# Where sequence 0's second stage runs in a loop of state-space scans

**Profiler page.** The page is one execution under the profiler, slowest core; times in us unless marked ns, Lnnn a source line. Parts: engine busy times, 40 slices in busy tenths (PEclk is TensorE's granted clock), DMA queues, the critical chain, the costliest instruction groups (busy, mean ns, idle before and its releaser), DMA issues.

```text
span 120.9 us, 1700 instructions; the slowest of 8 cores (118.8 to 120.9 us)
## 1 busy us (share of the span) xinstructions
PE 90.7 (75%) x519; PEld 55.4 (46%) x522; DVE 99.7 (82%) x163; ACT 62.8 (52%) x191; POOL 77.7 (64%) x105
## 2 busy tenths in 40 slices
PE   6569996943999676799359889983992697789470
PEld 4247885511674242263113354650871454448170
DVE  0582898999967999999999999845999789999900
ACT  4444775599173957356872434444256654234161
POOL 2601645994959887779877773289926632685941
PEclk9986999997556999557985555899999559999999
DMA  3894120001110000000000000000000000000011
GB/s 95 108 273 160 47 51 0 5 11 46 33 43 0 3 8 0 0 0 0 0 0 0 0 0 5 0 0 0 3 0 0 0 3 0 5 0 0 0 41 46
DMA packets 3513, 2.98 MB, mean 25 GB/s; under 512 B 688, under 2 KB 3248, under 8 KB 3504
## 3 DMA queue, kind: packets, MB, share of 16 engines
q1 hardware_dynamic: 3504, 2.87, 9.5%
HBM read 1.82 MB, written 0.26 MB: 17 GB/s over the span
## 4 chain that ended last, share of the span: by engine, by line
DVE 36%; PE 34%; issue 11%; ACT 7%; POOL 5%; DMA 4%; SPq 1%; POOLq 1%; DVEq 0%
PE bank L1017 33%; DVE hh L790 9%; DVE bank L782 6%; DMA mat<-in_mats 4%; DVE hp L931 3%; ACT av L469 3%; DVE hn L933 3%; POOL rstd L350 2%; DVE ham L913 2%; DVE hv L909 1%; DVE xn L890 1%; DVE xsc L886 1%; POOL ve L348 1%; DVE rec L865 1%; DVE hri L918 1%
## 5 line engine op out<-in xcount | busy, mean ns | idle before, releaser
L340 POOL TENSOR_TENSOR pp<-hh,crep 128x512 f32<-128x512 f32 x31 | 39.3, 1271 | 13.6 <-DVE hh L790 12.2
L790 DVE TENSOR_TENSOR_SCAN hh<-av,bank 128x512 f32<-128x512 f32 x32 | 38.6, 1208 | 0.0
L469 ACT ACTIVATE av<-bank,asc 128x255 f32<-128x255 f32 x64 | 26.8, 474 | 19.5 <-PE bank L1017 19.1
L1017 PE MATMUL bank<-du,sel 96*128 96x256 bf16 x104 | 20.8, 334 | 11.5 <-DVE hh L790 11.5
L782 DVE TENSOR_TENSOR bank<-bank,brep 128x512 f32<-128x512 f32 x32 | 21.8, 681 | 5.0 <-PE bank L1017 4.9
L1017 PEld LDWEIGHTS bank<-du,sel 96*128 96x128 bf16 x104 | 9.5, 113 | 25.6 <-DVE hh L790 15.4
L1017 PE MATMUL bank<-pp,red 128*32 128x256 f32 x128 | 13.4, 516 | 0.0
L1017 PE MATMUL bank<-idle 128*128 128x512 bf16 (+1 forms) x39 | 9.9, 390 | 1.3 <-DVE idle L714 1.2
L1017 PE MATMUL bank<-x2T,wmix 128*128 128x128 f32 (+1 forms) x36 | 8.2, 379 | 2.1 <-ACT x2T L582 2.1
L1017 PEld LDWEIGHTS bank<-x2T,wmix 128*128 128x128 f32 x36 | 6.1, 221 | 4.1 <-ACT x2T L582 2.9
L1017 PEld LDWEIGHTS bank<-idle 128*128 128x128 bf16 x42 | 4.6, 112 | 4.1 <-DVE idle L714 1.2
(11 more groups left out here) (161 smaller groups left out, 181.4 us busy)
## 6 DMA issues: line engine op xcount, KB each, us to landing
du<-part SPq DMA_DIRECT2D x24, 32.0 KB, 1.9
mat<-in_mats SPq DMA_DIRECT2D x1, 640.0 KB, 7.8
wq<-in_wq SPq DMA_DIRECT2D x1, 560.0 KB, 6.6
out_rows<-yo SPq DMA_DIRECT2D x4, 64.0 KB, 1.5
first<-in_first SPq DMA_DIRECT2D x1, 229.0 KB, 3.2
mat<-in_mats SPq DMA_DIRECT2D x1, 128.0 KB, 4.8
first<-in_first SPq DMA_DIRECT2D x1, 128.0 KB, 4.7
mat<-in_mats SPq DMA_DIRECT2D x1, 64.0 KB, 3.3
```

What stands on the lines that cost most here:

```text
L340: nc.gpsimd.tensor_tensor(seqs(pp[i % NH][:, :]), seqs(hh[i % NH][:, :]), slots(crep, i), ALU.mult).then_inc(read_g, 1)
L469: ins = nc.scalar.activation(a[:, k, 1:SEQ], dt[:, k, 1:SEQ], ACT.Exp, scale=asc[:, g:g + 1])
L790: nc.vector.tensor_tensor_scan(hh[i % NH][:, :], av[i % NB][:, :], bank[U_BANK[i % NU_BANK]][:, :], 0.0, ALU.mult, ALU.add).then_inc(state ...
L1017: return nc.tensor.matmul(o, lhsT, rhs, start=start, stop=stop, **kw)
```

**Old kernel.**

| what | value |
| --- | --- |
| measured time, median of 3 (lowest to highest) | 123.0 us (121.93 to 123.2) |
| the profiled execution's own time; its span on the slowest core | 122.7 us; 120.9 us |
| spans of the 8 cores | 118.8 to 120.9 us |
| busy share: VectorE, TensorE, GpSimd, ScalarE | 82%, 75%, 64%, 52% |
| start to start of two scans of VectorE, from 58.95 to 70.91 us | 1.71 us |
| last scan ends (VectorE) | 73.2 us |
| the last item's read starts (VectorE) | 73.46 us |
| gate product of sequence 0 starts (TensorE) | 76.62 us |
| first norm of sequence 1 starts on GpSimd | 79.46 us |

**Computes.**

```python
x = layernorm(x + scan(x))            # h = exp(A dt) h + (dt x) b ;  y = sum_n h c + D x
x = layernorm(x + fourier(x))         # two DFTs and a sparse weight: linear in the row
x = layernorm(x + rwkv(x))            # k, v, r = products of mixed rows; exp(k), two decayed
                                      # sums along time, their quotient, times sigmoid(r), times Wo
x = layernorm(x + fp4_ffn(x))         # blockwise 4-bit rounding, gate, up, silu, down
```

**Modification.** The norms and the Fourier rows of sequence 0 move up by one to three items. The transposition, the key product and the value product of sequence 0 move on TensorE from behind the last spread to items 26, 27 and 28 of the loop. The clamp, the two decayed sums, the key-value multiplication and the denominator move on VectorE from behind the last scan to the places behind scans 26, 28 and 29, and ScalarE's parts of them to items 26, 29 and 31. The inverse and the gate product of sequence 0 stay behind the loop. The last batches of each sequence are summed four items behind the reads instead of five.

```diff
--- before.py
+++ after.py
@@ -60,7 +60,7 @@
 BATCHES = [[i, i + 1] for i in range(0, NI, 2)]
 BATCH_OF = [b for b, items in enumerate(BATCHES) for _ in items]
 B0 = BATCH_OF[N0 - 1] + 1
-RED_LAG = 5
+RED_LAG = [5] * (B0 - 1) + [4] * (len(BATCHES) - B0 + 1)
 VEC_READS = (NI - 1,)
 READ_COUNT = [sum(j not in VEC_READS for j in range(i + 1)) for i in range(NI)]
 READ_COUNT_V = [sum(j in VEC_READS for j in range(i + 1)) for i in range(NI)]
@@ -403,9 +403,9 @@
 
                     pool.wait_ge(w_steps, 3)
                     nc.gpsimd.tensor_tensor(blocks(wn[:, :]), blocks(wq[:, :]), spread(wri[:, :]), ALU.mult).then_inc(w_pool, 1)
-                if i == N0 + 4:
+                if i == N0 + 2:
                     rsqrt(0, 0, sq1, rs1)
-                if i == N0 + 6:
+                if i == N0 + 5:
                     rsqrt(1, 0, sq2, rs2)
 
             numerator(0)
@@ -651,18 +651,21 @@
 
                     nc.scalar.preload_act_table_set("exp_and_others")
                 prep(i)
+                if i == N0 + 3:
+                    y_out(0)
                 if i == N0 + 4:
-                    y_out(0)
-                if i == N0 + 5:
                     squares1(0)
+                if i == N0 + 7:
+                    squares2(0)
                 if i == N0 + 9:
-                    squares2(0)
+                    x2_rows(0)
                 if i == N0 + 10:
-                    x2_rows(0)
-
-            x2_out(0)
-            key(0)
-            key_value_first(0)
+                    x2_out(0)
+                if i == N0 + 13:
+                    key(0)
+                if i == N0 + 15:
+                    key_value_first(0)
+
             y_out(1)
             y_out(2)
             gate(0)
@@ -957,17 +960,19 @@
                     positive(1)
                 if i == 5:
                     weight_scales()
+                if i == N0 + 4:
+                    fourier_rows(0)
+                if i == N0 + 10:
+                    clamp(0)
+                if i == N0 + 12:
+                    key_scan(0)
+                    key_value(0)
+                if i == N0 + 13:
+                    denominator(0)
+                    key_value_scan(0)
                 if i == NI - 1:
-                    clamp(0)
-                    if i in VEC_READS:
-                        read(i)
-                if i == N0 + 6:
-                    fourier_rows(0)
-
-            key_scan(0)
-            key_value(0)
-            denominator(0)
-            key_value_scan(0)
+                    read(i)
+
             inverse(0)
             rounded_weights(0)
             time_mix(0)
@@ -1250,15 +1255,18 @@
                 if i == 3:
                     skip()
                 prep(i)
-                while summed < len(BATCHES) and BATCHES[summed][-1] + RED_LAG <= i:
+                while summed < len(BATCHES) and BATCHES[summed][-1] + RED_LAG[summed] <= i:
                     reduce_batch(summed)
                     summed += 1
-                if i == N0 + 5:
+                if i == N0 + 4:
                     pe.wait_ge(a_prep, prepared['woc'])
                     centred(0)
-            x2_transpose(0)
-            key_product(0)
-            value_product(0)
+                if i == N0 + 10:
+                    x2_transpose(0)
+                if i == N0 + 11:
+                    key_product(0)
+                if i == N0 + 12:
+                    value_product(0)
             for b in range(summed, len(BATCHES)):
                 reduce_batch(b)
             gate_product(0)
```

**After the run.** The kernel now needs 2.5% more time.

The changed kernel took 126.14 us (median of 4, 124.61 to 126.33) where the kernel before took 122.8 (121.93 to 123.2). The ratio is 1.0254, with a 95% interval of 1.0156 to 1.0353: slower, by about 3 us. The profiled execution is the shortest of the four (124.61 us, span 122.8 us on core 0). In the other three the slowest core had a span of 124.3 to 124.5 us and a mean granted clock of 0.836 to 0.849, where the profiled one has 0.861, so the trace is of a faster execution than the median.

What follows compares the result with a forecast made beforehand. VectorE was taken to bound the loop, with no idle time. A balance of 0.25 us (1.85 later, 1.6 back) plus 0.9 and 0.4 gave about 1.5 us, a little less for overlap: 124.3 us, between 121.9 and 126.0.

Steps and rivals of the forecast that it cites:

- the moved work at 1.85 us: VectorE, sequence 0: work from the first decayed sum to the inverse moves ahead of the last read, ending it 1.85 us later.
- The gain on TensorE of 1.6 us: TensorE behind the last read: only the last of three queued batches is left, so 1.6 us of 2.45 come back.
- the remaining sum at 0.8 us: TensorE behind the last read: the last batch, a third of the three that took 2.45 us, takes some 0.8 us.
- Late spreads at 0.9 us: Late in the loop: VectorE waits about 0.7 us for spread 28, perhaps as much behind the value product; 0.9 for both.
- The gate product at 1.2 GHz, taken at 0.4 us: Behind the loop: TensorE's unbroken stretch is broken up; the gate product may take 1.9 us instead of 1.13, half counted.

**Why the direction was right and the size too small.**

The forecast was 124.3 us, between 121.9 and 126.0: 1.3 us slower than 123.0. The measured median of 126.14 us lies just above that range. The forecast took the moved VectorE work at 1.85 us, a wait of VectorE for late spreads at 0.9, a gate product partly at 1.2 GHz at 0.4, and 1.6 back for batch sums gone from behind the last read.

- **Main cause.** From scan 23 to the last read VectorE never waits, on any core, so whatever is put between its scans moves the end of the loop. The change put the two decayed sums, a product and an addition of sequence 0 there. They had stood behind the last read, where VectorE had time: the next step of the path waited for TensorE and GpSimd. With these four put back behind the last read, together with ScalarE's scaled copy of their product, and all else of the change kept, the kernel took 123.06 us, against 126.14 for the change and 122.8 before (ratio to before 1.0006, 0.9962 to 1.005). The last read came 2.9 us earlier behind the clamp (8.39 us for 11.29).
- **The step that was mis-sized: the moved work at 1.85 us.** That was its duration behind the loop, where GpSimd was idle. In the loop it cost 2.9 us. The second sum took 1.75 us there instead of 0.68, because it started 0.16 us after a GpSimd read. With the addition in front of it moved one scan later, it started 0.16 us before that read and took 0.67 us; the read took 1.56 us for 1.27, and the kernel 124.94 us. In these rows the one that starts first keeps its own time, and the other takes longer. Both have two operands in SBUF. The Trainium skill, page "SBUF — State Buffer", section "SBUF: two separate sides", says that a VectorE operation with two SBUF inputs and a GpSimd operation that reads SBUF lock one port pair, that the first to start gets it for its whole instruction, and that the other fully blocks. These traces agree on who loses, and roughly on how much: the sum lost 1.07 us of the 1.20 that it shared with the read, and in the other order the read lost 0.29 of 0.51. A loop scan, with one operand in PSUM, takes 1.21 us beside GpSimd's reads all through the loop.
- **The gain on TensorE of 1.6 us** was right in kind and came to 1.15. Two of three batch sums went from behind the last read. The gate product started 1.90 us behind that read's start on all cores, against 3.05 before in the median of the cores: 1.15 us. The forecast took the remaining sum at 0.8 us; at 1.2 GHz it took 1.08.
- **Late spreads at 0.9 us** were wrong. The forecast had VectorE wait for the spreads queued behind the key and value products, each costed at 1.9 us, at 1.2 GHz. It took an item to leave TensorE about a microsecond to spare, which its own rows do not give: six spread matmuls took 1.46 us, an item has four (0.97 us), and that leaves 0.7 of the 1.71. Even so VectorE had no idle time from scan 23 to the last read. On core 0 TensorE was busy 3.7 of the 4 us from 57 to 61, at 1.2 GHz; then the granted clock rose to 0.95, and the products took 1.13 and 1.03 us. On core 7 the granted clock was only 0.68 from 60 to 66 us, and VectorE did not wait there either. Whether it would have waited with both products at 1.2 GHz, no run shows.
- **The gate product at 1.2 GHz, taken at 0.4 us**, half of the 0.77 that 1.9 us for 1.13 would cost, happened in full and a little larger: 2.08 us for 1.13, 0.95 us, on all cores. Behind the burst in the loop TensorE ran out of work for 2.68 and 3.16 us, and its granted clock was 0.50 from 70 to 79 us. Idle matmuls in these gaps brought the gate product back to 1.13 us and the kernel from 126.14 to 124.26 us. Against the kernel before, though, the shorter queue pays for it: from the last read to the gated quotient it took 5.82 us, and 6.03 in the median of the cores before. So it is a cost of the new order, and not what made it slower than the old one.
- **The sum.** The terms as measured are 2.9 - 1.15 + 0 + 0.95 = 2.7 us, where the forecast had 1.85 - 1.6 + 0.9 + 0.4 = 1.55 and took 1.3 of it. Another 0.4 us lies in the gate and up products of the FFN, 24.0 us for 23.6 from the first maximum of the FFN input to the last hidden product on the slowest cores, and the forecast had no term for it. That makes 3.1 us against the 3.3 measured. The forecast was 1.8 us too low. It would have been 2.7 too low without the 0.9 for a wait that never came: that is luck. The 0.4 us was not isolated. It goes with the granted clock of the last part of that stretch, from 15 us behind its start: the stretch took 23.6 us at a clock of 0.97 (core 2 before), 24.0 at 0.93 (core 0 after) and 23.3 at 1.00 (core 7 of either kernel).

**What to carry to other kernels.**

Work that is moved into a loop costs the time of the engine that bounds it: look at which engine has no idle rows there, and move only what runs on the others. Re-cost each moved instruction beside its new neighbours: here one with two SBUF operands that started just behind a GpSimd read took 1.07 us longer, and the same one started just ahead did not, so the place of one instruction can be worth a microsecond. Then look at what the freed time runs into. And work taken out of a queue in front of a critical step may have kept TensorE's clock up; after it, look at the duration of the step as well as at its start.

**What had not been expected.**

- The 1.07 us beside GpSimd are decided by which of the two starts 0.16 us ahead, and are the same on all 8 cores (1.75 us each). Moving one addition let the last read of VectorE fall behind GpSimd's numerator in its turn (1.19 us for 0.74), so only 0.6 us of the 1.07 reached TensorE.
- Idle matmuls helped when the gap was long (8 of them in the gap ahead of the last read's sum, 1.9 us at full clock), and not when it was short: at 1.2 GHz five of them took 2.31 us for 1.25 and ended behind the event they were to bridge. As the metric is the slowest core, and it was one of three such cores, the microsecond that five others had gained there did not show in the time.
- The densest stretch of TensorE inside the loop (57.3 to 65.7 us in the changed kernel, core 0) had a granted clock of 0.50 from 57 to 61 us and of 0.95 from 61 to 66, while before, the stretch with the same products at the end of the loop had 0.50, on all cores, from 66 to 73 us. The Trainium skill, page "TensorE: Matmul & The Clock Gate", section "What's actually happening", says that the throttled clock is the default and activity releases it; the changed kernel's rows agree. Before, TensorE was busy 6.1 to 6.5 us of those 7 and the clock stayed low, so what sets the moment of the rise is open.
